# Order of the last attention batch, the output blocks before the second FFN block, row transposes in two halves, and the last down block by row tiles

## The diff under test

In the last attention batch, the first inversion moves from steps 10 and 11 to 12 and 13, and at step 27 POOL computes the inverse deviation of the first FFN rows before it adds residual rows 2 and 3, not after. The output blocks run in two parts, three of four channel chunks after `gate_up(0)` and the last chunk after `gate_up(1)`, instead of all after `gate_up(2)`; the first down block moves to after `gate_up(3)`. The row transposes for the next FFN batch run one half after `gate_up(9)` and one after `gate_up(10)`, each before a down block, instead of both together after a down block. The last down block is finished and read row tile by row tile, and two of the four last residual sums move from DVE to POOL.

```diff
@@ POOL, turn(b, last) of attention
-                if n == 10:
+                if n == (12 if last else 10):
                     times_reciprocal(b * O, 0)
...
+                if last and n == 27:
+                    pool.wait_ge(ffn.ln_step["in"], AGGR)
+                    pool.tensor_tensor(ffn.norms["in"]["rstd"][:], ffn.norms["in"]["varpe"][:], minus_half[:], ALU.pow).then_inc(ffn.ln_rstd["in"], 1)
                 if n == (27 if last else 25) and b:
                     add_residual(b, 2)
                     add_residual(b, 3)
...
-                if last and n == 27:
-                    pool.wait_ge(ffn.ln_step["in"], AGGR)
-                    pool.tensor_tensor(ffn.norms["in"]["rstd"][:], ffn.norms["in"]["varpe"][:], minus_half[:], ALU.pow).then_inc(ffn.ln_rstd["in"], 1)
@@ ACT, turn(b, last) of attention
-                inverted = {2: b * O - 1, 10: b * O, 20: b * O + 1, 28 if last else 26: b * O + 2}.get(n, -1)
-                refined = {3: b * O - 1, 11: b * O, 21: b * O + 1, 29 if last else 27: b * O + 2}.get(n, -1)
+                inverted = {2: b * O - 1, 12 if last else 10: b * O, 20: b * O + 1, 28 if last else 26: b * O + 2}.get(n, -1)
+                refined = {3: b * O - 1, 13 if last else 11: b * O, 21: b * O + 1, 29 if last else 27: b * O + 2}.get(n, -1)
@@ DVE, last_out
             for t in range(T):
                 take_out(SIDES + t, B, t)
+            for t in range(T):
                 dve.wait_ge(side_free, SIDES + t + 1)
                 stats("out", y, t)
@@ PE, side_piece and last_blocks
+            if what == "o" and n == B:
+                pe.wait_ge(c_l, (B - 1) * O + c + 1)
...
-                if c == 0:
+                if c == 0 and n < B:
                     pe.wait_ge(c_l, n * O)
...
-        def last_blocks():
-            pe.wait_ge(side_free, SIDES)
-            pe.wait_ge(c1_out, B * O)
+        def last_blocks(lo, hi):
+            if lo == 0:
+                pe.wait_ge(side_free, SIDES)
+                pe.wait_ge(c1_out, B * O)
             for t in range(T):
-                for c in range(KC):
+                for c in range(lo, hi):
                     side_piece(SIDES + t, B, ("o", t), c)
@@ SP, the last rows (replaces end_rows for the last batch)
+        def last_rows(n):
+            sp.dma_start(x_res[:], middle[n + 1].rearrange("(t p) h -> p t h", p=P)).then_inc(res_in, 16)
+            for i in range(EARLY):                     # EARLY = 2
+                for ready, done, t in ((r_ready, n * T, EARLY + i), (r_early, 0, i)):
+                    sp.wait_ge(ready, done + i + 1)
+                    sp.dma_start(out[n, t * P:t * P + P, :], y[:, t, :]).then_inc(rows_out, 16)
@@ POOL, end of the FFN
         inverse_std("out", B - 1)
+        pool.wait_ge(res_in, B * 16)
+        for t in range(EARLY):
+            pool.wait_ge(yn_ready, (B - 1) * T + t + 1)
+            pool.tensor_tensor(y[:, t, :], y[:, t, :], x_res[:, t, :], ALU.add).then_inc(r_early, 1)
@@ ACT, FFN (TURN = 10, F = 12)
-        def x_high(n):
-            for c in range(KC):
+        def x_high(n, half):
+            for c in (2 * half, 2 * half + 1):
...
                 act.activation(gate[:, f % 2, :], ring[:, f % 2, 0, :], ACT.Silu, scale=gs[:, f:f + 1]).then_inc(silu, 1)
+                if TURN - 1 <= f < F - 1 and b < B - 1:
+                    x_high(b + 1, f - TURN + 1)
                 act.wait_ge(fused, k + 1)
...
                 act.copy(fuse_h[:, f % 2, :], fuse[:, f % 2, :]).then_inc(fh, 1)
-                if f == TURN - 1 and b < B - 1:
-                    x_high(b + 1)
@@ DVE, FFN
-        def x_low(n):
-            for c in range(KC):
+        def x_low(n, half):
+            for c in (2 * half, 2 * half + 1):
...
-                if first and f == 3:
+                if first and f == 2:
                     shared.last_out()
...
-                if f == TURN - 1 and b < B - 1:
-                    x_low(b + 1)
+                if TURN - 1 <= f < F - 1 and b < B - 1:
+                    x_low(b + 1, f - TURN + 1)
...
-        take_down(B - 1)
-        stats("out", y, B - 1)
-        moments("out", B - 1)
-        normalise("out", y, yn_ready, B - 1)
-        add_residual(B - 1)
+        last = B - 1
+        dve.wait_ge(rows_out, last * T * 16)
+        for t in range(T + 1):
+            if t < T:
+                dve.wait_ge(last_done, t + 1)
+                dve.tensor_tensor(y[:, t, :], acc[:, t, :], ds_rows[:], ALU.mult).then_inc(y_ready, 1)
+            if t > 0:
+                dve.wait_ge(y_ready, last * T + t)
+                dve.bn_stats(norms["out"]["stats"][:, t - 1, :], y[:, t - 1, :]).then_inc(ln_stat["out"], 1)
+        moments("out", last)
+        normalise("out", y, yn_ready, last)
+        dve.wait_ge(res_in, B * 16)
+        for t in range(EARLY, T):
+            dve.wait_ge(yn_ready, last * T + t + 1)
+            dve.tensor_tensor(y[:, t, :], y[:, t, :], x_res[:, t, :], ALU.add).then_inc(r_ready, 1)
@@ PE, FFN
                 gate_up(b, f, first)
-                if first and f == 2:
-                    shared.last_blocks()
-                k = b * F + f - 2
-                if k >= 0:
+                if first and f == 0:
+                    shared.last_blocks(0, KC - 1)
+                if first and f == 1:
+                    shared.last_blocks(KC - 1, KC)
+                if f >= TURN - 1 and f < F - 1 and b < B - 1:
+                    transposes(b + 1, f - TURN + 1)
+                if first and f == 3:
+                    down(0, 0, True)
+                if not first or f >= 3:
+                    k = b * F + f - 2
                     down(k // F, k % F, k < F)
-                if f == TURN - 1 and b < B - 1:
-                    transposes(b + 1, 0)
-                    transposes(b + 1, 1)
...
-        down(B - 1, F - 1, False)
+        pe.wait_ge(fl, B * F)
+        for t in range(T):
+            toks = slice(t * P, t * P + P)
+            pe.matmul(acc[:, t, :], fuse_h[:, (F - 1) % 2, toks], down_q[:, F - 1, :], start=False, stop=False)
+            pe.matmul(acc[:, t, :], fuse_l[:, (F - 1) % 2, toks], down_q[:, F - 1, :], start=False, stop=True).then_inc(last_done, 1)
```

More of the change, by code:

```diff
@@ L1244, in ffn_pass @@
     rows_out = sem("rows_out_ffn")
+    last_done = sem("last_down_added")
+    r_early = sem("row_sum_ready_last")
+    EARLY = 2
     @block.sync
@@ L1269, in _ @@
             end_rows(b - 1)
-        end_rows(B - 1)
+        last_rows(B - 1)
         sp.wait_ge(rows_out, B * T * 16)
```

## The program it belongs to

```python
x = x + layernorm(attention(layernorm(x)))     # q, k, v, softmax per head, context, @ Wo + bo
h = layernorm(x)                               # no learned scale
gate = silu((h @ fp8(gate_w)) * gate_scale)
up   = (h @ fp8(up_w)) * up_scale
x = x + layernorm(((gate * up) @ fp8(down_w)) * down_scale)
```

## Where the time went without the edit

| what | before |
|---|---|
| time, median of three runs (lowest to highest) | 1616.28 us (1612.85 to 1616.88) |
| span of the profiled execution (the page gives this span as its only time) | 1611.9 us |
| busy share of the span: PE, DVE, ACT, POOL | 95%, 67%, 56%, 45% |
| granted TensorE clock, mean over the span | 0.985 |
| 1032.0 to 1038.0 us: PE busy, granted clock | 0.02 us, 0.50 |
| 1060.0 to 1066.0 us: PE busy, granted clock | 5.77 us, 0.50 |
| end: last matmul ends; four multiplications (L1390); four row statistics (L1330); four residual sums (L1346) | 1597.9 us; 2.48 us; 2.46 us; 2.50 us |

### Profiler output for the unedited kernel

One profiled execution on the slowest core, in us unless ns is written; L12 is line 12 of the kernel. 1 busy time (PEld: TensorE's weight loads), 2 busy tenths in 40 slices (PEclk: granted clock), 3 DMA queues, 4 the chain that ended last, 5 costly groups with the idle time before them and its releaser, 6 DMA issues.

```text
span 1611.9 us, 23370 instructions
## 1 busy us (share of the span) xinstructions
PE 1536.0 (95%) x8288; PEld 717.5 (45%) x8288; DVE 1087.0 (67%) x2002; ACT 904.1 (56%) x1622; POOL 718.1 (45%) x624
## 2 busy tenths in 40 slices
PE   5899999999999999999999998689999999999996
PEld 4433344344344334344344333145555555555553
DVE  5788889888888898898798887533525435244343
ACT  4287777787787787777777766722222222222221
POOL 3245556556556655645745732424323233232331
PEclk9899999999999999999999999899999999999998
DMA  4423223323323322322322323512010120101110
GB/s 135 95 50 100 62 65 92 103 63 88 110 64 86 109 67 83 109 65 84 104 66 67 91 62 92 155 46 92 27 52 27 52 79 27 52 27 53 53 53 27
DMA packets 95036, 118.26 MB, mean 73 GB/s; under 512 B 23364, under 2 KB 54084, under 8 KB 94916
## 3 DMA queue, kind: packets, MB, share of 16 engines
q1 hardware_dynamic: 94920, 116.77, 25.1%
HBM read 52.71 MB, written 21.50 MB: 46 GB/s over the span
## 4 chain that ended last, share of the span: by engine, by line
PE 82%; DVE 5%; ACT 4%; issue 3%; SPq 2%; POOL 2%; DMA 1%; POOLq 0%; DVEq 0%; ACTq 0%
PE side L1052 21%; PE ring L1428 20%; PE contexts L1130 12%; PE down_sums L1442 11%; PE scores L1114 9%; PE maxima_scores L1091 6%; DVE maxima L904 2%; ACT probs L812 1%; PE maxima_scores L1099 1%; PE down_sums L1052 1%; ACT qk_sum L741 1%; DVE channel_shift_bits L1025 1%; DVE xT_low_ffn L1351 1%; SPq L438 1%; SPq L481 1%
## 5 line engine op out<-in xcount | busy, mean ns | idle before, releaser
L904 DVE TENSOR_REDUCE maxima<-maxima_scores 128x1 f32<-128x512 f32 x1024 | 653.8, 681 | 100.4 <-PE maxima_scores L1091 94.9
L812 ACT ACTIVATE probs<-scores 128x512 f32<-128x512 f32 x1024 | 554.3, 599 | 195.8 <-PE scores L1114 192.3
L1091 PE MATMUL maxima_scores<-k_stack,q_stack 64*128 64x512 f16 x1024 | 324.4, 385 | 7.2 <-DVE maxima L904 5.3
L1114 PE MATMUL scores<-q_stack,k_stack 64*128 64x512 f16 x1024 | 314.1, 383 | 11.9 <-ACT probs L812 9.0
L1292 POOL TENSOR_TENSOR fuse_low<-fuse,fuse_high 128x512 fp32r<-128x512 f32 x96 | 137.4, 1431 | 376.1 <-ACT fuse_high L1314 376.1
L1130 PE MATMUL contexts<-probs,v_around_ones 128*32 128x512 f32 x2048 | 273.6, 606 | 4.1 <-ACT ctx_odd_groups L765 1.6
L1378 DVE SCALAR_TENSOR_TENSOR fuse<-ring,up_scale,gate 128x512 f32<-128x512 f32 x96 | 72.1, 751 | 298.6 <-PE ring L1428 288.6
L1314 ACT CAST fuse_high<-fuse 128x512 fp32r<-128x512 f32 x96 | 59.4, 619 | 293.8 <-PE down_sums L1442 271.8
L1114 PEld LDWEIGHTS scores<-q_stack,k_stack 64*128 64x128 f16 x1024 | 61.8, 94 | 320.1 <-ACT probs L812 212.0
L1442 PE MATMUL down_sums<-down_q,fuse_high 128*128 128x512 f32 x384 | 167.9, 437 | 1.1 <-issue 0.8
L1428 PE MATMUL ring<-xT_high_ffn,gate_q 128*128 128x512 f16 x384 | 147.5, 384 | 9.7 <-DVE xT_low_ffn L1351 5.9
(11 more groups left out here) (192 smaller groups left out, 2377.7 us busy)
## 6 DMA issues: line engine op xcount, KB each, us to landing
q_stack<-qkT SPq DMA_DIRECT2D x192, 64.0 KB, 2.0
k_stack<-qkT SPq DMA_DIRECT2D x192, 64.0 KB, 2.0
x_rows<-in_L_attn_hidden_states SPq DMA_DIRECT2D x8, 1024.0 KB, 5.6
x_residual<-in_L_attn_hidden_states SPq DMA_DIRECT2D x32, 256.0 KB, 2.9
middle_rows<-y SPq DMA_DIRECT2D x32, 256.0 KB, 3.5
x_rows_ffn<-middle_rows SPq DMA_DIRECT2D x8, 1024.0 KB, 5.6
x_residual_ffn<-middle_rows SPq DMA_DIRECT2D x8, 1024.0 KB, 7.8
out_rows<-y_ffn SPq DMA_DIRECT2D x32, 256.0 KB, 2.2
```

Source lines behind the costliest of these rows:

```text
L812: act.activation(probs[:, n % 2, j, :], work[(b * (GH * STEPS) + GH * n + j) % RING][:], ACT.Exp, scale=float(D) ** -0.5).then_inc(p_full, 1)
L904: dve.tensor_reduce(maxima[:, g % 2, at:at + 1], bank[:], AX.X, ALU.max).then_inc(rot_free, 1)
L1091: mm = pe.matmul(bank[:], q_st[half, s, qc * P:qc * P + P], k_st[half, s, :], start=True, stop=True)
L1114: mm = pe.matmul(work[i % RING][:], k_st[half, s, c * P:c * P + P], q_st[half, s, :], start=True, stop=True)
```

## Measured

Faster: a run takes 1.3% less time than it did.

| what | before | after |
|---|---|---|
| time, median (lowest to highest), four runs each | 1614.62 us (1612.85 to 1616.88) | 1594.42 us (1594.28 to 1596.02) |
| ratio of the times, 95% interval | | 0.9874 (0.986 to 0.9888) |
| span of the profiled execution | 1611.9 us | 1592.6 us |
| busy share: PE, DVE, ACT, POOL | 95%, 67%, 56%, 45% | 96%, 68%, 57%, 45% |
| granted TensorE clock, mean | 0.985 | 0.986 |

What follows compares the result with a forecast made beforehand. TensorE (PE) was taken to bound the kernel where the change acts, losing time only to a few waits. Terms 4 + 2.9 + 7 + 5.9 + 2.3 = 22 us gave 1594.5 us, 8 in 10 between 1588 and 1603.

Steps and rivals of the forecast that it cites:

- the output blocks ahead of the second FFN block: At the attention-to-FFN hand-over: they fill the 3.3 us hole, prevent the clock's fall and save 0.8 us before down; 7 us together.
- the row transposes in halves: At FFN batch ends: a down block after the half-wise transposes covers the copies, removing seven 0.8 us waits; 5.9 us.
- the moved inversion: In the last attention batch: moving the first inversion frees the time scores waited behind ACT; 2.9 us.
- the earlier inverse deviation: Before the first FFN rows: POOL computes it ahead of residual sums, returning 4 us of an 8.7 us wait.
- the end: At the kernel's end: multiplications and statistics start under the last matmuls and POOL takes two sums; 2.3 us gained.
- the 3.0 us: Behind the hand-over hole: without it the clock stays up, so 16 matmuls take 3.47 us, not 6.49; 3.0 us.
- strongest rival: At hand-over and batch ends: in-order ACT merely moves waits, about 1614 us; no own chance, within 0.3% got 0.04.

## Looking back

### Why the prediction was right, and where its terms were not

The cause of the gain is that TensorE, busy for 95% of the span before, lost its few long waits around the hand-over from attention to FFN and at the batch ends: the 8.7 us for the first FFN rows, the 3.3 us hole at the hand-over, the 2.9 us for exponentials and the seven waits of 0.8 us behind the row transposes are gone from the profile after, and one new wait of 4.6 us has come. Each part put alone into the kernel before shortened it: the output blocks ahead of the second FFN block 5.5 us of time (ratio 0.9966, interval 0.9955 to 0.9978), the row transposes in halves 0.4% (0.996, 0.9948 to 0.9973), the moved inversion 4.0 us (0.9975, 0.9965 to 0.9984), the earlier inverse deviation 2.4 us (0.9985, 0.9974 to 0.9995). Taken from the ratios, with 6.5 us for the second (0.4% of 1613.5), these are 18.4 us, and the whole change measured 20.2 us (ratio 0.9874, 0.986 to 0.9888): the gains add, within their intervals. The fifth part, the end, gained nothing.

POOL's inverse deviation ahead of its residual sums was counted at 4 us, not at the 8.7 us of the wait it removes, because the next denominator product still stands behind those sums and ACT then holds the exponentials: right in mechanism. With it alone moved, a wait of 4.3 us for exponentials came in place of the 8.7, because ACT's refine still stood behind POOL's residual sums. The size was 2.6 us alone, 2.8 in the changed kernel and 3.3 in the changed kernel with the last sums on DVE, each against the profile of before, so this term was counted too high. Against the estimate, the data of the residual sums came 0.6 us later in the changed kernel (11.1 us behind the statistics of the first FFN rows, before 10.5), and from ACT's refine to the first gate and up block it took 9.9 us and not 9.2; what made that 0.7 us was not isolated.

The first inversion two steps later was counted at 2.9 us, PE's longest wait for exponentials: it measured 3.7 us in its stretch of the last batch, alone and in the changed kernel. The 2.9 us is one wait; in that stretch PE's idle time fell by 3.3 us (5.45 to 2.19) and its busy time by 0.4. Where the clock fell behind that wait, as in two of the five profiles that have it, the stretch was 1.2 and 2.0 us longer still. In the changed kernel 1.65 us were lost soon after, which the prediction did not have: PE waited 1.73 us for loaded maxima (1.11 before), and from 1013.4 to 1017.0 us the granted clock was 0.53. With the inversion alone, and in the changed kernel with the last sums on DVE, that clock loss did not come.

The output blocks ahead of the second FFN block were counted at 7 us: 3.3 for the hole in which PE had nothing to run, 3.0 because 16 matmuls behind it would take 3.47 us and not 6.49, and 0.8 ahead of the first down block. Between the profiles before and after it is 7.4 us, and the same with this part alone. But the 3.0 us were the clock behind the hole, read from one execution. Five profiles with the hole have these 16 matmuls in 3.63 to 6.49 us, 4.9 on average, so that term is nearer 1.4 us on average, and the time of the part alone fell by 5.5 us.

The row transposes in halves were counted at 5.9 us for seven waits of 0.8 us: it was 7.0 us between the profiles, and 6.5 by the time of this part alone. The mis-sized term is the wait itself: the profile counts it from the end of the last transpose, while the 16 transposes and the gap together took 2.75 us before and two halves among other matmuls take 1.74.

The end was counted at 2.3 us gained, from multiplications and statistics under the last matmuls and from two residual sums on POOL: this step failed. It put the price of POOL's sums for DVE and for the stores at nothing. The row-tile order did give 1.3 us, but the end of the changed kernel is 0.6 us longer than before. With the two sums back on DVE and the stores in row order the end took 14.8 us instead of 16.65: beside POOL's sums four normalisations on DVE took 3.80 us and without them 1.91, and the stores had queued behind the third tile. The two causes were changed back together, so their shares are open. The stretching of DVE could have been read before: in the kernel before, the normalisations of the first FFN rows already take 2.85 us beside one POOL product, where four alone take 1.91.

That the total, 1594.42 us, lies 0.1 us from the predicted 1594.5 is luck in part. The forecast was 22 us off 1616.28, the median of three runs; the measured gain is 20.2 us, from 1614.62, the median with a fourth run, and over 23 and over 13 other runs the kernel before takes 1613.5. The gain itself came near because the errors of the terms offset each other: the transposes and the inversion were worth more, the end, the inverse deviation and the clock less. The prediction's strongest rival, that ACT, which runs in order, merely moves the waits, came true once, for 4.3 us behind the refine, and not at the batch ends, where no wait for the low part of the product appeared.

### What to carry to other kernels

A long wait of the busiest engine is worth removing only down to the next thing in the same queue: read what else stands behind the same late data (here a denominator product behind two residual sums) before counting the whole wait. Work that is ready early goes best into the hole of work that is ready late, in the queue of the engine that bounds the stretch, as the output blocks did. Before moving work to an engine that is idle, look in the trace whether the instructions of the two stretch when they run beside each other, and let stores go out in the order in which their rows become ready. A loss of clock read from one execution is not a fixed price: take a second profile before counting it.

### What the runs showed of the hardware

A DVE instruction can stretch beside a POOL instruction. The normalisation of one tile (tensor_scalar, 128x512 f32) takes 0.54 us in the median of the FFN's 32 tiles. In the last four it took 0.54 us at least, 1.01 in the median and 1.49 at most: the first two, started at about 1583.7 and 1584.2, lie ahead of POOL's sums or begin ahead of them; the last two, started at about 1584.6 and 1586.0, run beside them. The sums, too, took 1.43 us each, where such a sum took 1.28 in the median of the 32 in the kernel before. The same four normalisations alone took 1.91 us together, beside the sums 3.80. The kernel before shows it in another place:

```profile
1036.29 1.26 POOL L609 TENSOR_TENSOR denominators<-denominators,reciprocals 128x512 f32<-128x512 f32 x1
1036.35 2.85 DVE L991 TENSOR_SCALAR x_rows_ffn<-x_rows_ffn,mean_in_ffn,rstd_in_ffn 128x512 f32<-128x512 f32 x4 [10.42 <-POOL rstd_in_ffn L699]
```

One of these four took 1.48 us, the others 0.54; all five profiles with this order have 2.85 us here, and the three in which the inverse deviation runs earlier, with no product beside it, have 1.91 or 1.92. The Trainium skill, page "SBUF — State Buffer", section "Who interferes with whom", states that tensor_scalar can enter a mode that takes the ports which DVE shares with GpSimd, and that whichever comes first holds them for its whole instruction. The trace agrees in kind: a normalisation that started behind a POOL instruction lasted 1.48 us, about as long as one POOL sum (1.43), and the second of the last four, begun at 1584.2 ahead of the first sum (1584.41), kept its 0.54. The mode itself is not visible in these rows.

The clock behind the same hole, the one at the hand-over that the output blocks fill, is not the same from one execution to the next. After 3.3 us in which PE had nothing to run, the granted clock was 0.50 in one profile of the kernel before (1060.0 to 1066.0 us) and 1.00 in the run with the transposes alone (1061.3 to 1065.0 us); 0.50 is the 1.2 GHz level and 1.00 the 2.4 GHz level. The windows of that run (us, busy times, clock, DMA):

```profile
1057.90:1061.30 3.40, 0.15 (x1) 0.00 (x0) 0.75 (x1) 2.50 (x3) 2.63 (x3) 1.00 0.85 207
1061.30:1065.00 3.70, 3.64 (x17) 1.85 (x18) 0.75 (x2) 2.41 (x4) 3.62 (x3) 1.00 0.56 208
```

PE is busy for 0.15 us in the first window and the clock, the third figure from the end, stays at 1.00 in both. The Trainium skill, page "TensorE: Matmul & The Clock Gate", section "What's actually happening", says of the start of a kernel that the number of matmuls at the lower clock varies between runs of that kernel. Here it is a hole in mid-kernel that varies: the two profiles of the unchanged kernel have 6.49 and 5.31 us for the same 16 matmuls, and all five with the hole (3.3 or 3.6 us) 3.63 to 6.49.
